# Issuing sixteen bias transfers in an earlier block, and counting pairs ahead of a step's state matmuls

## The chip, the cores and the metric

The kernel runs on one core of one Trainium2 chip. The metric is the device time of one execution in microseconds; the kernel before took 4055.74 us (median of three executions).

The engines are named as in the profile: TensorE (PE; its weight loads PEld), VectorE (DVE), ScalarE (ACT), GpSimd (POOL) and SyncE (SP), which here only issues DMA transfers. Each runs its own queue of instructions in order; they meet through semaphores: `wait_ge(sem, n)` holds the whole queue of an engine until the semaphore has reached n.

## What is computed

Two layers with a residual each: windowed attention with a position bias, and a mixture of experts whose router is a recurrent network.

```python
def attn(x, ...):                       # x: 8 x 512 x 128, 16 heads of 8, window K = 13
    q, k, v = split(x @ qkv_w.T + qkv_b)
    attn = einsum('bhld,bhlkd->bhlk', q, k[window]) + rpb[:, bidx]
    return (softmax(attn) @ v[window]) @ proj_w.T + proj_b

def ffn(x, ...):                        # 8 experts, 2 chosen; G = 1024
    h0 = x.mean(axis=1) @ ctx_w.T + ctx_b
    def step(h, xw_t):                  # 512 steps, for 8 sequences at once
        hw = h @ gru_w_hh.T             # 8 x 1024 by 1024 x 3072
        r = sigmoid(xr + hr); z = sigmoid(xz + hz); n = tanh(xn + r * hnn)
        return (1.0 - z) * n + z * h
    routing = l2norm(all h, per expert) # 8 parts of 128 of each h
    scores = (1 - cos(x @ expr_w.T, routing)) * (1 + penalty)
    # the two best experts of each token, their weights by softmax, plus a shared expert
x = x + layernorm(attn(layernorm(x)))
x = x + layernorm(ffn(layernorm(x)))
```

`rpb` is the position bias, 16 heads by 25 values. Each token takes 13 neighbouring values of each head; near the ends of a sequence the 13 are shifted.

## The kernel before

The program is a chain of blocks (`with nc.Block()`), in each of which every engine has its own list of work.

The **first block** (lines 135 to 220) loads and turns the small weights. SP issues the weight loads (line 143), eight loads of x (147), the projection bias, `qkv_bias` and `ctx_bias` (149 to 152), and then waits for the last eleven of these on `in_ready`. ScalarE waits for the same semaphore before its last instruction (line 220). VectorE has no work in it.

The **second block** (336 to 621) is the attention. A software pipeline runs over the 8 sequences: while one is scored (step s), the one before is multiplied with its values (v), and the one before that is normed (c). SP begins it with the transfers that build `bias_win`, the bias of each token laid out by partition: four for the four groups of 128 tokens (line 342, most rows, each a broadcast of the same 13 values of 16 heads) and twelve of one row each for the shifted windows at the ends (347). Each adds 16 to `bias_in`. Behind them SP issues the loads of `w_ih` (349) and `w_hh` (300). VectorE waits for all sixteen once, in the first step that scores, ahead of line 422, which adds the bias to the scores.

Then come blocks that turn `w_hh` and `w_ih` into two float16 parts each (to 715) and prepare the first state (to 940).

The **recurrence** is the block from line 1090 to 1364: 512 steps, written out in 32 tiles (n) of 16 steps (k). In one step TensorE does token products (`token_share`, `token_n`, line 1157: 8 or 16 matmuls), expert products in even steps (825), and the state products (`state_share`, 1149: 128 matmuls of 384 columns on 32-column tiles). These are split in two halves of the state: 32 for bank half 0 and 16 for bank half 1 on the first half of the state, then 32 and 48 on the second. VectorE and ScalarE turn each half of the result into a new half of the state; `to_low` (line 1278) writes it into `h_parts` and frees TensorE by `h_ready`. VectorE runs step k's part behind TensorE's step k.

The routing of the tokens rides along, two tiles late. For tile n-2 VectorE does one part of `route` at the end of each of the steps 2 to 10 (n >= 2): dots, ranks, the chosen experts; part 8, in step 10, writes `picked_16` (line 982) and raises `routed` to 18(n-2) + 13. `count_pairs` on TensorE waits for exactly this value and counts the picks by two matmuls with 8 columns (1005, 1006). In steps 12 to 14 VectorE reads the counts (parts 9 to 11).

Of the kernel before, what the change touches and what calls it, by code (L numbers as in the profile page):

```python
# [14 lines left out]
P = 128  # L15
# [3 lines left out]
def sandwich(nc, x, qkv_w, qkv_b, rpb, proj_w, proj_b, w_ih, w_hh, expr_w, ctx_w, ctx_b,  # L19
             gate_w, up_w, down_w, sgate_w, sup_w, sdown_w, out):  # L20
    B, L, C = x.shape
    HEADS = rpb.shape[0]
    K = (rpb.shape[1] + 1) // 2
    NS = K // 2
# [3 lines left out]
    TPS = L // P  # L28
# [27 lines left out]
    with ctx:  # L56
        def sb(name, shape, dt=F32):
            return ctx.enter_context(nc.sbuf_tensor(name, shape, dt))

        def sem(name):  # L60
            return ctx.enter_context(nc.semaphore(name))
# [42 lines left out]
        bias_win = sb("bias_win", [P, TPS, HEADS, K])  # L104
# [21 lines left out]
        bias_in = sem("bias_in")  # L126
# [8 lines left out]
        with nc.Block() as block:  # L135
            @block.sync
            def _(sp):
                for n, (q, parts, _) in enumerate(small):
                    if n >= 2:
                        sp.wait_ge(raw_tr, n - 1)  # L140
                    at = 0
                    for w, m in parts:
                        sp.dma_start(raw[q][:, at * P:(at + m) * P].rearrange("p (m k) -> p m k", m=m),
                                     w.rearrange("(m p) k -> p m k", p=P)).then_inc(raw_in[q], 16)
                        at += m
                for b in range(B):
                    sp.dma_start(x_all[:, b * TPS:(b + 1) * TPS, :],
                                 x[b].rearrange("(t p) c -> p t c", p=P)).then_inc(in_ready, 16)
                sp.dma_start(proj_bias[:, :], bass.AP(tensor=proj_b.tensor, offset=0, ap=[[0, P], [1, C]])).then_inc(in_ready, 16)
                sp.dma_start(qkv_bias[:, :], qkv_b.rearrange("(n p) -> p n", p=P),  # L150
                             allow_slow_non_contiguous=True).then_inc(in_ready, 16)
                sp.dma_start(ctx_bias[:, :], ctx_b.rearrange("(c p) -> p c", p=P),
                             allow_slow_non_contiguous=True).then_inc(in_ready, 16)


                sp.wait_ge(in_ready, 16 * (3 + B))

            @block.gpsimd
# [177 lines left out]
        with nc.Block() as block:  # L336
            @block.sync
            def _(sp):

                for t in range(TPS):  # L340
                    lo, hi = (NS if t == 0 else 0), (P - NS if t == TPS - 1 else P)
                    sp.dma_start(bias_win[lo:hi, t, :, :],
                                 bass.AP(tensor=rpb.tensor, offset=NS, ap=[[0, hi - lo], [2 * K - 1, HEADS], [1, K]])
                                 ).then_inc(bias_in, 16)
                for n in range(NS):
                    for row, t, col in ((n, 0, 2 * NS - n), (P - NS + n, TPS - 1, NS - 1 - n)):
                        sp.dma_start(bias_win[row:row + 1, t, :, :], rpb[:, col:col + K].unsqueeze(0)).then_inc(bias_in, 16)
                for g in range(3):
                    sp.dma_start(raw[1][:, g * G:(g + 1) * G].rearrange("p (m k) -> p m k", k=C),
                                 ih_rows[:, g * GM:(g + 1) * GM, :]).then_inc(max_in[1], 16)  # L350
                load_hh(sp, 0, 0).then_inc(max_in[0], 16)

                def store(b):
                    sp.wait_ge(x2_done, b + 1)
                    sp.dma_start(x2_dram[bass.ds(b, 1)].rearrange("b (t p) c -> p (b t) c", p=P), x2).then_inc(x2_stored, 16)
                    sp.wait_ge(xn2_done, b + 1)
                    sp.dma_start(xn2_dram[bass.ds(b, 1)].rearrange("b (t p) c -> p (b t) c", p=P), xn2).then_inc(xn2_stored, 16)

                with sp.Fori(0, B - 1) as b:
                    store(b)  # L360
                    sp.wait_ge(max_read, b + 1)
                    load_hh(sp, 0, b + 1).then_inc(max_in[0], 16)
                sp.wait_ge(max_read, GM)
                load_hh(sp, 0, 0).then_inc(rec_in[0], 16)
                store(B - 1)
# [435 lines left out]
        wrap_read = sem("wrap_read")  # L801
# [200 lines left out]
        def count_pairs(pe, m):  # L1002

            pe.wait_ge(routed, ROUTE * m + 13)
            nc.tensor.matmul(count_place(m)[:, 0:NEXP], count_16[:, 0, :], picked_16[:, :], start=True, stop=True)
            nc.tensor.matmul(count_place(m)[:, NEXP:2 * NEXP], count_16[:, 1, :], picked_16[:, :], start=True,
                             stop=True).then_inc(counted_ps, 1)
# [82 lines left out]
        with nc.Block() as block:  # L1090
# [51 lines left out]
            @block.tensor  # L1142
            def _(pe):
                def state_share(k, half, chunks):
                    q = k % 2
                    for c in chunks:
                        for s in range(2):
                            for j in range(4):
                                last = nc.tensor.matmul(psum[32 * j:32 * j + 32, bank_of(k, half), 0:3 * P], h_parts[:, q, c, :],  # L1149
                                                        w_hh_s[:, s, half, 4 * c + j, :, :].rearrange("p g r -> p (g r)"),  # L1150
                                                        start=False, stop=(c == CH - 1 and s == 1), skip_group_check=True)
                    return last

                def token_products(columns, place):
                    for s in range(2):
                        for j in range(4):
                            last = nc.tensor.matmul(psum[32 * j:32 * j + 32, columns, 0:2 * P], x_now[:, :],  # L1157
                                                    w_ih_s[:, s, j, place:place + 2, :].rearrange("p g r -> p (g r)"),
                                                    start=(s == 0), stop=False, skip_group_check=True)
                    return last  # L1160

                def token_share(k, half):

                    return token_products(bank_of(k, half), 2 + 2 * half)

                def token_n():

                    token_products(XN_BANK, 0).then_inc(xn_ps, 1)

                pe.wait_ge(x_staged, 1)  # L1170
                token_n()
                token_share(0, 1)

                def step(n, k):
                    q = k % 2
                    t1 = n * SP_T + k + 1
                    if q == 0:
                        pe.wait_ge(bank_free[0], t1)
                        token_share(k, 0).then_inc(x_used, 1)
                        e = k // 2 - EXPR_FROM  # L1180
                        if e == 0:
                            pe.wait_ge(tile_staged, n + 1)
                            pe.wait_ge(expr_read, n + 1)
                        last = expr_products(e % NEXP)
                        if e == -1:
                            last.then_inc(expr_ps, 1)
                    else:
                        pe.wait_ge(x_staged, n * PAIRS + k // 2 + 2)
                        pe.wait_ge(xn_read, n * PAIRS + k // 2 + 1)
                        token_n()  # L1190
                        token_share(k + 1, 1)

                    pe.wait_ge(h_ready[0], t1)
                    pe.wait_ge(hi_ready[0], t1)
                    state_share(k, 0, range(0, HALF))
                    pe.wait_ge(bank_free[1], t1)
                    state_share(k, 1, range(0, EARLY))
                    pe.wait_ge(h_ready[1], t1)
                    pe.wait_ge(hi_ready[1], t1)
                    state_share(k, 0, range(HALF, CH)).then_inc(gates_ps[0], 1)  # L1200
                    state_share(k, 1, range(EARLY, CH)).then_inc(gates_ps[1], 1)
                    if k == 11 and n >= 2:
                        pe.wait_ge(wrap_read, n + 2)
                        count_pairs(pe, n - 2)
                    if k == 0:

                        pe.wait_ge(kept, n * SP_T + 2)
                        pe.wait_ge(wrap_read, n + 1)
                        if n >= 3:
                            pe.wait_ge(routed, ROUTE * (n - 3) + 15)  # L1210
                        state_products(pe).then_inc(tile_ps, 1)

                over_tiles(step)

            @block.vector
# [759 lines left out]
```

## Time and profile before

| what | value |
|---|---|
| three executions | 4047.99, 4055.74, 4079.34 us |
| the profiled execution: device time | 4047.99 us |
| its span in the profile | 4046.2 us |
| TensorE busy | 3765.3 us, 93% |
| VectorE busy | 2983.9 us, 74% |
| ScalarE busy | 1776.9 us, 44% |
| GpSimd busy | 327.5 us, 8% |
| mean granted clock of TensorE | 0.973 of full |

The profile is one execution. A row of a timeline gives the start in us from the start of the span, the time in us, the engine, the line of the kernel, the operation, what it writes and reads, and the number of instructions merged in it; in brackets stands the idle time of the engine before it and what ended that. The granted clock is 1.00 at TensorE's full clock of 2.4 GHz and 0.50 at 1.2 GHz. "issue" is time in which an engine waited for nothing that the profile shows.

### The profile page before, as it was taken

To read this page: it belongs to the slowest core of one execution; us is meant where nothing else is said; L and a number is where in the kernel's file an instruction comes from. 1 tells how busy PE (TensorE), PEld (TensorE's weight loads), DVE (VectorE), ACT (ScalarE), POOL (GpSimd) and SP (SyncE) were. 2 spreads that over 40 slices of the span, in tenths; PEclk is the share of its full clock that TensorE was granted. 3 is DMA by queue.
4 is the path that set the end of the run, shared out by engine and by line. 5 is a ranking of instruction groups with operands and counts; after the bars stand their busy time and mean duration, and the time that the engine had idled before them with its cause. 6 is when DMAs were issued, how large, how long until landed. Compare 5 with 4: busy or idle time off the path is not lost. (4 is left out here: it accounts for less than half of the span.)

```text
span 4046.2 us, 180937 instructions
## 1 busy us (share of the span) xinstructions
PE 3765.3 (93%) x76068; PEld 2597.2 (64%) x76068; DVE 2983.9 (74%) x14310; ACT 1776.9 (44%) x6271; POOL 327.5 (8%) x621
## 2 busy tenths in 40 slices
PE   6999478999999999999999999999999999999885
PEld 5677345666666666666666666666666666666553
DVE  4878645777777777777777777777777777777645
ACT  1211333444444444444444444444444444444434
POOL 2111000000000000000000000000000000000134
PEclk9979689999999999999999999999999999999898
DMA  2111498000000000000000000000000000000223
GB/s 70 30 38 60 148 155 36 3 6 6 6 6 6 6 6 6 6 6 6 6 6 6 6 6 6 6 6 6 6 6 6 6 6 6 6 6 5 67 56 99
DMA packets 153885, 94.68 MB, mean 23 GB/s; under 512 B 51748, under 2 KB 144676, under 8 KB 153092
## 3 DMA queue, kind: packets, MB, share of 16 engines
q1 hardware_dynamic: 148548, 73.97, 9.3%
q8 instruction: 595, 9.75, 1.0%
q0 software_dynamic: 4544, 9.35, 0.7%
q14 instruction: 198, 1.62, 0.1%
HBM read 49.82 MB, written 33.46 MB: 21 GB/s over the span
## 5 line engine op out<-in xcount | busy, mean ns | idle before, releaser
L1149 PE MATMUL psum<-room,h_parts 128*32 128x384 f16 x65536 | 2836.6, 327 | 79.3 <-DVE h_parts L1278 45.5
L1149 PEld LDWEIGHTS psum<-room,h_parts 128*32 128x32 f16 x65536 | 1864.0, 97 | 964.1 <-DVE h_parts L1278 275.4
L1240 DVE STREAM_TRANSPOSE turned<-psum 128x128 f32<-128x128 f32 x1024 | 311.5, 304 | 575.4 <-PE psum L1149 575.0
L1342 ACT ACTIVATE r_by<-gates 128x32 f32<-128x32 f32 x1024 | 255.3, 249 | 926.9 <-DVE gates L1219 926.9
L1266 DVE TENSOR_TENSOR_SCAN state<-w_by,h_terms 128x128 f32<-128x128 f32 x1024 | 434.9, 425 | 141.4 <-ACT h_terms L1348 1.5
L1351 ACT ACTIVATE h_parts<-state 128x32 f16<-128x32 f32 x1024 | 282.5, 276 | 502.9 <-DVE state L1266 502.9
L841 DVE CUSTOM_DVE_ANT_0 products<-routes 128x128 f32<-128x128 f32 x1855 | 479.5, 271 | 3.7 <-PEq L1090 1.9
L1258 DVE TENSOR_TENSOR_SCAN pre_n<-r_by,n_terms 128x96 f32<-128x96 f32 x1024 | 366.4, 358 | 24.5 <-ACT r_by L1342 4.1
L1219 DVE TENSOR_TENSOR gates<-turned 128x32 f32<-128x32 f32 x2048 | 363.0, 177 | 0.0
L1250 DVE STREAM_TRANSPOSE n_terms<-psum 128x128 f32<-128x128 f32 x1024 | 332.0, 324 | 0.0
L1348 ACT ACTIVATE h_terms<-pre_n 128x32 f32<-128x32 f32 x1024 | 270.2, 264 | 121.8 <-DVE pre_n L1258 5.2
L1345 ACT ACTIVATE w_by<-gates 128x32 f32<-128x32 f32 x1024 | 269.4, 263 | 79.4
L1243 DVE STREAM_TRANSPOSE turned<-psum 128x128 f32<-128x128 f32 x1024 | 296.7, 290 | 0.0
L1157 PE MATMUL psum<-w_ih_s,x_now 128*32 128x256 f16 x6160 | 266.6, 275 | 11.9 <-POOL x_now L1109 8.7
L1109 POOL COPY x_now<-xs_room 128x32 f16<-128x32 f16 x257 | 78.9, 307 | 2378.6 <-PE psum L1157 2369.9
L1278 DVE SCALAR_TENSOR_TENSOR h_parts<-state 128x32 f16<-128x32 f32 x1024 | 217.5, 212 | 17.6
L1157 PEld LDWEIGHTS psum<-w_ih_s,x_now 128*32 128x32 f16 x6160 | 172.3, 97 | 56.7 <-POOL x_now L1109 8.9
L1360 ACT COPY history<-h_parts 128x128 f16<-128x128 f16 x512 | 159.5, 312 | 59.2 <-ACT h_parts L1351 8.0
L1361 ACT ACTIVATE h_terms<-state 128x64 f32<-128x64 f32 x512 | 165.4, 323 | 0.0
L841 DVE DVE_READ_ACCUMULATOR2_ANT gram_now<- 128x1 f32 x1855 | 153.7, 83 | 0.0
L1362 ACT COPY h_terms<-state 128x64 f32<-128x64 f32 x512 | 153.4, 300 | 0.0
L546 PEld LDWEIGHTS psum<-head_of,room 128*128 128x128 f32 x832 | 119.4, 224 | 29.1 <-issue 22.5
(225 smaller groups left out, 2777.6 us busy)
## 6 DMA issues: line engine op xcount, KB each, us to landing
xs_room<-in_L_ffn_gru_w_hh_dram SPq DMA_DIRECT2D x16, 1536.0 KB, 6.9
pairs_scratch<-zero_row SPq DMA_DIRECT2D x1, 17280.0 KB, 113.2
room<-pairs_scratch SPq DMA_DIRECT2D x78, 64.5 KB, 1.8
bias_win<-xn_scratch SPq DMA_DIRECT2D x64, 64.0 KB, 2.3
room<-outs_scratch SPq DMA_DIRECT2D x32, 128.0 KB, 2.4
room<-in_L_attn_x_dram SPq DMA_DIRECT2D x8, 256.0 KB, 5.4
x_scratch<-room SPq DMA_DIRECT2D x8, 256.0 KB, 2.3
xn_scratch<-room SPq DMA_DIRECT2D x8, 256.0 KB
```

Of the source, the lines that this page charges most:

```text
L841: return nc.vector.tensor_tensor_reduce(products[:, k % 4, :], a, b_, 1.0, 0.0, ALU.mult, ALU.add, gram_now[:, e, k:k + 1])
L1149: last = nc.tensor.matmul(psum[32 * j:32 * j + 32, bank_of(k, half), 0:3 * P], h_parts[:, q, c, :], w_hh_s[:, s, half, 4 * c + j, :, :].re ...
L1157: last = nc.tensor.matmul(psum[32 * j:32 * j + 32, columns, 0:2 * P], x_now[:, :], w_ih_s[:, s, j, place:place + 2, :].rearrange("p g r -> ...
L1219: return nc.vector.tensor_tensor(gates[:, half, g, :], by_part[:, :, 2 * q + 1], by_part[:, :, 2 * q], ALU.subtract)
L1240: nc.vector.transpose(turned[:, half, 0, :], gate_bank(k, half, 0)).then_inc(r_turned[half], 1)
L1243: nc.vector.transpose(turned[:, half, 1, :], gate_bank(k, half, 1)).then_inc(z_turned[half], 1)
L1250: nc.vector.transpose(n_terms[:, :, here, 0:2].rearrange("p q k s -> p k q s"), gate_bank(k, half, 2)).then_inc(bank_free[half], 1)
L1258: nc.vector.tensor_tensor_scan(row(pre_n[:, half, :, :]), row(r_by[:, half, :, :]), row(n_terms[:, q, here, :]), 0.0, ALU.mult, ALU.add).t ...
L1266: nc.vector.tensor_tensor_scan(row(state[:, here, :]), row(w_by[:, half, :, :]), row(h_terms[:, here, :]), 0.0, ALU.mult, ALU.add).then_in ...
L1345: nc.scalar.activation(w_by[:, half, :, 2], gates[:, half, 1, :], ACT.Sigmoid, scale=by_neg_unscale).then_inc(w_done[half], 1)
L1348: nc.scalar.activation(h_terms[:, here, 0], pre_n[:, half, :, 2], ACT.Tanh, scale=by_unscale).then_inc(n_done[half], 1)
L1351: nc.scalar.activation(part(h_parts[:, 1 - q, half * HALF:(half + 1) * HALF, :], 2 * (1 - q) + 1), by_chunk(state[:, here, 3]), ACT.Copy, ...
```

## The change

Two pieces of code move; nothing is added or taken away.

The sixteen transfers into `bias_win` move from the start of the second block to the first block, behind the load of `ctx_bias` and ahead of SP's wait on `in_ready`. Their semaphore and its wait ahead of line 422 stay as they are.

`count_pairs` with its waits moves from the end of step 11, behind all state products, to the middle of that step: behind the token products, ahead of the waits for the new state and the state products of the same step.

```diff
@@ first block, SP @@
+                for t in range(TPS):
+                    lo, hi = (NS if t == 0 else 0), (P - NS if t == TPS - 1 else P)
+                    sp.dma_start(bias_win[lo:hi, t, :, :],
+                                 bass.AP(tensor=rpb.tensor, offset=NS, ap=[[0, hi - lo], [2 * K - 1, HEADS], [1, K]])
+                                 ).then_inc(bias_in, 16)
+                for n in range(NS):
+                    for row, t, col in ((n, 0, 2 * NS - n), (P - NS + n, TPS - 1, NS - 1 - n)):
+                        sp.dma_start(bias_win[row:row + 1, t, :, :], rpb[:, col:col + K].unsqueeze(0)).then_inc(bias_in, 16)
                 sp.wait_ge(in_ready, 16 * (3 + B))
@@ second block, SP: the same nine lines are taken out @@
...
@@ recurrence, TensorE @@
                         pe.wait_ge(xn_read, n * PAIRS + k // 2 + 1)
                         token_n()
                         token_share(k + 1, 1)
+                        if k == 11 and n >= 2:
+                            pe.wait_ge(wrap_read, n + 2)
+                            count_pairs(pe, n - 2)
 
                     pe.wait_ge(h_ready[0], t1)
                     pe.wait_ge(hi_ready[0], t1)
...
                     state_share(k, 0, range(HALF, CH)).then_inc(gates_ps[0], 1)
                     state_share(k, 1, range(EARLY, CH)).then_inc(gates_ps[1], 1)
-                    if k == 11 and n >= 2:
-                        pe.wait_ge(wrap_read, n + 2)
-                        count_pairs(pe, n - 2)
                     if k == 0:
```

## Rows read from the trace of the kernel before

**Rows 1.** The page: the span, and the costliest group of instructions (busy, mean ns).

```profile
span 4046.2 us, 180937 instructions
...
L1149 PE MATMUL psum<-room,h_parts 128*32 128x384 f16 x65536 | 2836.6, 327 | 79.3 <-DVE h_parts L1278 45.5
```

**Rows 2.** One stretch: length, busy PE, PEld, DVE, ACT, POOL, clock, DMA, GB/s.

```profile
1300.00:1400.00 100.00, 98.57 (x2302) 67.36 (x2298) 77.97 (x411) 48.33 (x182) 4.72 (x12) 1.00 0.02 6
```

**Rows 3.** Timeline of TensorE, steps 9 to 13 of one tile.

```profile
1327.14 5.52 PE L1149 MATMUL psum<-room,h_parts 128*32 128x384 f16 x128 [0.19 <-DVE h_parts L1278]
...
1338.62 0.62 PE L1157 MATMUL psum<-w_ih_s,x_now 128*32 128x256 f16 x16
1339.44 5.52 PE L1149 MATMUL psum<-room,h_parts 128*32 128x384 f16 x128 [0.19 <-DVE h_parts L1278]
1344.89 0.18 PE L1005 MATMUL psum<-picked,count 128*128 128x8 f16 x1
...
1345.03 0.40 PE L1157 MATMUL psum<-w_ih_s,x_now 128*32 128x256 f16 x8
...
1345.78 5.38 PE L1149 MATMUL psum<-room,h_parts 128*32 128x384 f16 x128
...
1351.80 1.49 PE L1149 MATMUL psum<-room,h_parts 128*32 128x384 f16 x32 [0.20 <-DVE h_parts L1278]
```

**Rows 4.** Timeline of VectorE at the end of step 10 of that tile.

```profile
1339.12 0.19 DVE L1278 SCALAR_TENSOR_TENSOR h_parts<-state 128x32 f16<-128x32 f32 x1
...
1341.11 0.23 DVE L1278 SCALAR_TENSOR_TENSOR h_parts<-state 128x32 f16<-128x32 f32 x1
...
1341.66 0.16 DVE L982 TENSOR_TENSOR picked<-spread 128x8 f16<-128x8 f32 x1
```

**Rows 5.** Timeline of SP's issues; the fourth row is one of the third's twelve.

```profile
13.30 0.49 SPq L152 DMA_DIRECT2D ctx_bias<-in_L_ffn_ctx_b_dram  x1
17.95 11.62 SPq L342 DMA_DIRECT2D bias_win<-in_L_attn_rpb_dram  x4
29.61 16.69 SPq L347 DMA_DIRECT2D bias_win<-in_L_attn_rpb_dram  x12
...
29.61 9.34 SPq L347 DMA_DIRECT2D bias_win<-in_L_attn_rpb_dram  x1
...
46.34 2.62 SPq L349 DMA_DIRECT2D xs_room<-in_L_ffn_gru_w_ih_dram  x3
```

**Rows 6.** Timeline of the first 60 us: ScalarE and VectorE.

```profile
17.49 0.20 ACT L220 ACTIVATE qkv_bias<-qkv_bias 128x1 f32<-128x1 f32 x1 [5.08 <-DMA ctx_bias<-in_L_ffn_ctx_b_dram]
...
17.99 0.87 DVE L309 BATCH_NORM_STATS2 stats<-room 128x6 f32<-128x128 f32 x4 [17.99 <-PEq L135]
...
53.35 1.56 DVE L422 TENSOR_TENSOR room<-psum,bias_win 128x832 f32<-128x832 f32 x1 [14.16 <-PE psum L546]
```

**Rows 7.** Waits of SP's queue: us in total, times, longest.

```profile
SPq L135 <- DMA ctx_bias<-in_L_ffn_ctx_b_dram: 3.7, 1, 3.7
```

**Rows 8.** Timeline of TensorE, first tiles: after the first, two later, the last of ten stalls.

```profile
540.69 0.40 PE L1157 MATMUL psum<-w_ih_s,x_now 128*32 128x256 f16 x2 [3.18 <-issue]
...
604.61 5.59 PE L1149 MATMUL psum<-room,h_parts 128*32 128x384 f16 x90 [2.35 <-issue]
...
614.14 6.25 PE L1149 MATMUL psum<-room,h_parts 128*32 128x384 f16 x108 [2.41 <-issue]
...
675.89 5.09 PE L1149 MATMUL psum<-room,h_parts 128*32 128x384 f16 x77 [2.12 <-issue]
```

**Rows 9.** Stretches around four of these stalls; columns as in rows 2.

```profile
537.50:547.00 9.50, 6.32 (x74) 3.22 (x75) 3.07 (x16) 3.19 (x10) 0.50 (x2) 0.64 1.18 158
...
576.50:584.00 7.50, 4.54 (x102) 3.01 (x105) 3.76 (x19) 1.82 (x7) 0.31 (x1) 1.00 1.17 245
...
602.20:609.00 6.80, 4.45 (x70) 2.50 (x72) 1.91 (x10) 1.20 (x5) 0.00 (x0) 0.75 1.17 165
...
621.50:628.50 7.00, 4.98 (x122) 3.65 (x124) 3.65 (x18) 2.29 (x9) 0.00 (x0) 1.00 0.62 93
```

More of the change, by code:

```diff
@@ L338, in _ @@
             def _(sp):
[L340 to L347, printed above, removed]
                 for g in range(3):
```

## The prediction

> **What bounds the kernel now.** I read the page first, for the busy shares, then TensorE's and VectorE's share in stretches of 100 us, then one pair of steps of the recurrence in order of time on both engines, and last the first 60 us with SP's queue. The span is 4046.2 us, and one line of TensorE, 1149, has 2836.6 us of it [rows 1]. From about 690 to 3750 us the kernel does nothing but the recurrence, and there TensorE is busy 98.57 us of each 100 at full granted clock, with VectorE at 78 [rows 2]. So what counts in that stretch is whatever keeps TensorE from its next matmul; VectorE's idle time is not the bound, but its results are what TensorE starts on.
>
> One pair of steps takes 1339.44 - 1327.14 = 12.30 us, 6.15 a step [rows 3]. A step is a loop: VectorE needs the first 80 of the 128 state matmuls, TensorE needs VectorE's new state half, and the rest of TensorE's work (48 state matmuls, 16 or 8 token matmuls, 2 expert matmuls in even steps) just fills the time between. In the odd step the slack is the 0.19 us before line 1149. TensorE has no other slack in the pair, so what a wait takes beyond that lengthens the pair by as much.
>
> At the start two things matter. All engines leave the first block together: ScalarE's last work there ends at 17.69 us, VectorE, which has no work in the block, starts at 17.99, and SP's next issue is at 17.95 [rows 5, 6]. SP itself was last in there, waiting 3.7 us for the transfer that it had issued at 13.30 [rows 5, 7]. And SP issues the sixteen bias transfers from 17.95 to 46.3 us, 11.62 us for four and 16.69 for twelve [rows 5]. It is blocked for most of it, one small transfer alone holding it until 38.95. Today that time is free: the only reader, line 422, starts at 53.35 us, released by TensorE, not by a transfer [rows 6].
>
> **Part A, the bias transfers.** No transfer is added or taken away; sixteen issues move ahead of SP's wait, and ahead of the end of the first block. What the move hides is SP's wait of 3.7 us [rows 7]. What it exposes is the issuing: the block can't end before SP reaches its end. SP finishes the issue of ctx_bias at 13.30 + 0.49 = 13.79 us. If the sixteen take as long as now, 46.30 - 17.95 = 28.35, SP is through at 42.14, and with the 0.4 us that lie between the end of SP's wait and the next block today (13.79 + 3.7 = 17.5, next start 17.95) the others start at about 42.55 instead of 17.99: 24.6 us late. That is the low end. The high end: at 13.8 us the loads of x are still in flight (ctx_bias, behind them, lands near 17.5), and if no bias transfer moves before that, the blocked part ends where it ends now, SP is through at 46.3 and the others are 28.7 us late. I take 26, since the queue is blocked by slow bias transfers and these start to move before the last load has landed, but not at once. Nothing hides it: VectorE, ScalarE and TensorE all begin the second block with the first norm, which waits for nothing but the block. The w_ih and w_hh loads, queued behind the bias today (46.34 us [rows 5]), come earlier against the work; nobody waits for them, so that brings nothing. The covered wait at line 422 stays covered.
>
> **Part B, the pair count.** The wait on `routed` and two small matmuls leave the end of step 11 and go ahead of its state matmuls, in 30 of 32 tiles (n from 2 to 31). First what is given back: with the count at its old place, the steps 11 and 12 take 1351.80 - 1339.44 = 12.36 us, against 12.30 without [rows 3]. So it costs 0.06 us now: the count holds the next tokens up, but the pause lets step 12 run its matmuls without a break (5.38 instead of 5.52).
>
> Then the new wait. `routed` reaches the wanted number when line 982 is done. This is the last thing that VectorE does in step 10: it starts at 1341.66 and ends at 1341.82, after both halves of the new state (ends 1339.31 and 1341.34) and two dot products [rows 4]. TensorE has its tokens done at 1338.62 + 0.62 = 1339.24 and today starts the state matmuls at 1339.44, 0.13 after the first half is there. With the same 0.13 the count starts at 1341.95. The count takes 1345.03 - 1344.89 = 0.14 on the queue, so the state matmuls start at 1342.09, 2.65 us late. All 128 now run without the break for the second half, which is there already: this step then takes 6.02, as the step that starts at 1345.78 does today [rows 3], and the next one 6.15. Step 13 therefore starts at 1342.09 + 6.02 + 6.15 = 1354.26 instead of 1351.80: 2.46 us a tile, over 30 tiles 73.8 us. Queued behind the waiting count are all matmuls of the step, and through them VectorE's next transposes and everything on ScalarE. No slack takes it up: the 0.19 us of an odd step is inside the sum.
>
> **The clock.** The stall leaves TensorE idle from 1339.24 to 1341.95, 2.7 us. Before shows such stalls in the same loop, with the same matmuls: ten between 537 and 676 us, of 2.0 to 3.7 us (while a 17 MB store and the code fetches share the transfer engines) [rows 8]. After seven of them the granted clock drops from full (2.4 GHz) to half (1.2 GHz), after three not; by length, four of six between 2.0 and 2.6 us, three of four longer ones. Two with a fall and two without are in [rows 9]. What a fall costs: after the stall that ends at 614.14, 108 matmuls take 6.25 us; 128 without a break take 5.38 at full clock, one 0.33 (327 ns [rows 1]), so 108 take 107/127 of (5.38 - 0.33) + 0.33 = 4.58, and the fall costs 1.67. After the one that ends at 604.61, 90 take 5.59 against 3.87: 1.72 [rows 3, 8]. I take 1.6, as a part may fall on matmuls with some slack. Two thirds of 30 stalls by 1.6 are 32 us. The ends: no fall 0, a fall each time 48.
>
> The Trainium skill, TensorE: Matmul & The Clock Gate, section Why this matters for your kernels, warns of idle gaps between bursts that are longer than this one. By that rule this stall would be short enough, and the 32 us would go. The trace speaks against leaning on it: four of six gaps below 2.6 us lost the clock here.
>
> **The sum** is 26 + 73.8 + 32 = 131.8, say 132. The profiled execution took 4048.0 us, 1.8 more than its span; that gives 4180. The three executions lie at 4048.0, 4055.7 and 4079.3, the profiled one being the fastest, so the median stands 7.7 higher. A new median falls between: I forecast 4184 us.
>
> **Rivals.**
> - Clock kept. The stalls of 2.7 us come after 2.5 us and more of dense matmuls each time, not in a stretch with other stalls. Then 26 + 74 = 100, some 4152. For it three of ten stalls, against it seven. 0.12.
> - Clock lost each time, or for twice as long, as after the stall from 537.5 us (clock 0.64 over 9.5 us [rows 9]). 26 + 74 + 48 to 90: 4200 to 4242. 0.10.
> - SP's late end costs nothing, since the other engines don't wait for SP at the end of the block. For it: ScalarE too leaves its last wait there at 17.49 us, so its time alone would explain the start at 17.95. Against it: SP is in the same block, and its own last wait ended just as late. Then 74 + 32: 4158. 0.07.
> - Not slower: the count's wait is met before TensorE asks, so that part B costs nothing. This would need line 982 to end before 1339.31, 2.5 us sooner than it does; if VectorE's step 10 ran that far ahead, only part A stays: 26 - 2 = 24, 4076, within 1%. Nothing in the rows speaks for it: line 982 stands behind line 1278 on the same engine. If part A too cost nothing, it would be no change at all. 0.03.
>
> **How the numbers follow.** The forecast has 0.68, with its own range 4165 to 4205 (part A 24.6 to 28.7, one half to nine tenths of the stalls with a fall, and the draw of the median). The range of 8 in 10 takes in the kept clock and the lower part of the always lost one: 4142 to 4224. It leaves out the last rival, the top of the second, and the odd mishap. A change of under 1% (40 us) can't be told from none. All cases but the last are more than 1% slower: slower 0.96, same 0.03, faster 0.01.
>
> **What would show it.** In the profile after: SP's bias issues start near 13.8 us and end near 43; VectorE's first work is near 43.5 instead of 17.99. Line 1005 starts 0.13 after line 982, in each of the 30 tiles, with TensorE idle about 2.7 us before it (80 us in all, charged to VectorE at line 982), and the state matmuls right behind. The step pair with the count takes 14.8 us, or 16.4 with a fall; the stretch from tile 2 on is some 106 us longer, with granted clock below 1.00 in about two thirds of the stretches that hold a count. Wrong I would be if VectorE's start stayed near 18 us (part A), if the pair took 12.3 us (part B), or if the clock stayed at 1.00 in all of them.

## The result, and the profile after

| | before | after |
|---|---|---|
| median of the executions timed with it | 4066.02 us (4) | 4172.15 us (4) |
| lowest and highest | 4047.99 to 4079.34 | 4159.22 to 4180.43 |
| the profiled execution | 4047.99 us | 4181.37 us |
| its span | 4046.2 us | 4179.6 us |

The kernel after takes 1.0261 times as long, 95% interval 1.0204 to 1.0319: 106 us more, with an interval of 83 to 130 us. The two profiled executions stand 133.4 us apart (that of the kernel after is not among the four of its median). That is more than the medians do; where the rest comes from is a step of its own below.

Part A first. The timeline of SP's issues and of the first work of VectorE, which answers to [rows 5, 6]:

```profile
13.07 0.49 SPq L152 DMA_DIRECT2D ctx_bias<-in_L_ffn_ctx_b_dram  x1
13.60 13.39 SPq L158 DMA_DIRECT2D bias_win<-in_L_attn_rpb_dram  x4
...
27.03 16.36 SPq L163 DMA_DIRECT2D bias_win<-in_L_attn_rpb_dram  x12
44.04 2.56 SPq L349 DMA_DIRECT2D xs_room<-in_L_ffn_gru_w_ih_dram  x3
...
44.08 0.87 DVE L317 BATCH_NORM_STATS2 stats<-room 128x6 f32<-128x128 f32 x4 [44.08 <-PEq L135]
```

SP issues the bias transfers from 13.60 to 43.39 us, and all engines enter the second block 0.65 us later, at 44.04. VectorE's first work comes at 44.08 instead of 17.99: 26.09 us late. ScalarE had passed its own wait at 17.16, so it was SP that everyone waited for. The first addition of the bias, line 422, starts at 79.45 instead of 53.35, later by the same 26.1.

Part B, the timeline of TensorE in a tile without and in one with a fall of the clock, which answers to [rows 3]:

```profile
882.18 0.62 PE L1157 MATMUL psum<-w_ih_s,x_now 128*32 128x256 f16 x16
885.52 0.17 PE L1005 MATMUL psum<-picked,count 128*128 128x8 f16 x1 [2.71 <-DVE picked L982]
885.54 0.17 PE L1006 MATMUL psum<-picked,count 128*128 128x8 f16 x1
885.68 5.38 PE L1149 MATMUL psum<-room,h_parts 128*32 128x384 f16 x128
...
891.69 5.53 PE L1149 MATMUL psum<-room,h_parts 128*32 128x384 f16 x128
...
897.85 4.38 PE L1149 MATMUL psum<-room,h_parts 128*32 128x384 f16 x100 [0.19 <-DVE h_parts L1278]
```

```profile
987.18 0.17 PE L1005 MATMUL psum<-picked,count 128*128 128x8 f16 x1 [2.71 <-DVE picked L982]
...
987.31 6.76 PE L1149 MATMUL psum<-room,h_parts 128*32 128x384 f16 x128
...
994.72 5.54 PE L1149 MATMUL psum<-room,h_parts 128*32 128x384 f16 x128
```

And VectorE ahead of the first of the two, which answers to [rows 4]:

```profile
882.67 0.19 DVE L1278 SCALAR_TENSOR_TENSOR h_parts<-state 128x32 f16<-128x32 f32 x1
...
884.65 0.23 DVE L1278 SCALAR_TENSOR_TENSOR h_parts<-state 128x32 f16<-128x32 f32 x1
...
885.21 0.16 DVE L982 TENSOR_TENSOR picked<-spread 128x8 f16<-128x8 f32 x1
```

TensorE could start on the first state half at 882.67 + 0.19 + 0.13 = 882.99; it starts at 885.68, since the count stands in front and its input is ready at 885.37. That is 2.69 us late. In the first tile, step 11 then takes 891.69 - 885.68 = 6.01 us; in the second 994.72 - 987.31 = 7.41, because the 128 matmuls need 6.76 us instead of 5.38. The stretches of 10 us around the counts of these two tiles (columns as in [rows 2]):

```profile
882.00:892.00 10.00, 7.29 (x176) 5.15 (x168) 5.74 (x31) 3.26 (x14) 0.31 (x1) 1.00 0.01 2
983.50:993.50 10.00, 7.29 (x154) 4.26 (x146) 4.51 (x26) 2.83 (x11) 0.00 (x0) 0.83 0.01 2
```

A mean clock of 0.83 over ten microseconds is 3.4 us at half clock. Twelve of the thirty counts have it, eighteen keep 1.00. The first and the thirtieth count, first in the kernel before, then in the kernel after:

```profile
848.35 0.18 PE L1005 MATMUL psum<-picked,count 128*128 128x8 f16 x1
...
3727.93 0.18 PE L1005 MATMUL psum<-picked,count 128*128 128x8 f16 x1
```

```profile
885.52 0.17 PE L1005 MATMUL psum<-picked,count 128*128 128x8 f16 x1 [2.71 <-DVE picked L982]
...
3854.97 0.17 PE L1005 MATMUL psum<-picked,count 128*128 128x8 f16 x1 [2.71 <-DVE picked L982]
```

Over 29 tiles this is 99.30 us a tile before and 102.40 after. TensorE's waits in total:

```profile
PE psum L1005 <- DVE picked L982: 81.3, 30, 2.7
PE psum L1149 <- DVE h_parts L1278: 38.9, 190, 0.6
```

The rest of the 133.4 us sits mostly in the attention. The additions of the bias mark its sequences. In the kernel after:

```profile
79.45 1.56 DVE L422 TENSOR_TENSOR room<-psum,bias_win 128x832 f32<-128x832 f32 x1 [14.16 <-PE psum L546]
139.17 1.58 DVE L422 TENSOR_TENSOR room<-psum,bias_win 128x832 f32<-128x832 f32 x1 [8.06 <-PE psum L546]
180.76 1.59 DVE L422 TENSOR_TENSOR room<-psum,bias_win 128x832 f32<-128x832 f32 x1 [1.85 <-PE psum L546]
223.67 1.60 DVE L422 TENSOR_TENSOR room<-psum,bias_win 128x832 f32<-128x832 f32 x1 [1.85 <-PE psum L546]
282.39 1.58 DVE L422 TENSOR_TENSOR room<-psum,bias_win 128x832 f32<-128x832 f32 x1 [6.67 <-PE psum L546]
```

Two of these distances are 59.7 and 58.7 us, the others 41.6 and 42.9. In the kernel before the first was 45.25 (from 53.35 us [rows 6]), and only one was 58.7:

```profile
98.60 1.58 DVE L422 TENSOR_TENSOR room<-psum,bias_win 128x832 f32<-128x832 f32 x1 [3.24 <-PE psum L546]
...
183.13 1.60 DVE L422 TENSOR_TENSOR room<-psum,bias_win 128x832 f32<-128x832 f32 x1 [1.85 <-PE psum L546]
241.81 1.58 DVE L422 TENSOR_TENSOR room<-psum,bias_win 128x832 f32<-128x832 f32 x1 [6.67 <-PE psum L546]
```

In a long one TensorE runs at half clock for more than half of the time. The first of the stretches below lies mostly in the first long sequence of the kernel after, the second behind it (columns as in [rows 2]):

```profile
100.00:150.00 50.00, 49.57 (x226) 41.26 (x224) 25.08 (x53) 4.79 (x7) 9.30 (x10) 0.62 0.00 1
150.00:190.00 40.00, 37.68 (x241) 28.72 (x239) 31.23 (x83) 8.36 (x12) 9.31 (x10) 1.00 0.05 14
```

So the two profiles differ by one such sequence. The account of the spans: the start 26.1; the attention 14.6 (the next block's first matmul is 40.75 us later, 478.1 against 437.3); the blocks up to the recurrence -2.4 (its first matmul at 562.3 against 524.0); the recurrence 94.2 (from its first to its last state matmul 3322.5 us against 3228.3); what follows it 0.9. Together 133.4.

### The profile page after: what moved, and what is told of

Read it like the earlier page. It is cut to its first block and busy times, and to the rows that moved or that the text cites. A ratio compares the mean times of both kernels' runs of the same rounds, so it can differ in the third digit from the quotient of the medians.

```text
span 4179.6 us, 180937 instructions
## 1 busy us (share of the span) xinstructions
PE 3793.9 (91%) x76068; PEld 2618.1 (63%) x76068; DVE 2983.3 (71%) x14310; ACT 1775.9 (42%) x6271; POOL 329.1 (8%) x621
## 5 line engine op out<-in xcount | busy, mean ns | idle before, releaser
L1278 DVE SCALAR_TENSOR_TENSOR h_parts<-state 128x32 f16<-128x32 f32 x1024 | 218.5, 213 | 17.6
```

## The experiments

Eight kernels were run, each against the kernel before on the same chip. Single executions of these kernels scatter by up to 50 us (the kernel before from 4045 to 4089 us in one set), so each is read by its stages first.

**a_only: part A alone.**

```diff
+  (first block) the sixteen bias transfers ahead of SP's wait
   sp.wait_ge(in_ready, 16 * (3 + B))
...
-  (second block) the same sixteen
```

> Part A alone: the sixteen bias issues in the first block, the count at its old place. Theory (the block waits for SP): VectorE's first work at 44 us as in the profile after (44.08), against 17.99 before, and nothing of it comes back: +26 us, about 4048 + 26 = 4074 for a run whose attention holds as many half-clock stretches as the profile before (one). Each further such stretch adds about 14.5 us (58.7 us between two additions of the bias instead of about 43), whatever the kernel. Rival (the move shifts the attention into a bad place, so that it costs more than 26 there): the attention's first and last additions are more than 26 us later, and two half-clock stretches every time. The recurrence keeps 99.3 us a tile in both theories.

Measured: 4089.53 us against 4062.28, ratio 1.0064 (1.003 to 1.0098), so the medians are 27 us apart. The profiled execution was a long one, 4117.7 us, with its first addition of the bias at 79.37 and three long sequences; the tile took 99.30 us, as before. The medians speak for the 26 us alone: had the move brought a further long sequence every time, they would lie 41 us apart or more, just outside the interval of 12 to 40 us. The fastest executions (4072.58 against 4045.32) are 27 us apart too.

**b_only: part B alone.**

```diff
                         token_share(k + 1, 1)
+                        if k == 11 and n >= 2:
+                            pe.wait_ge(wrap_read, n + 2)
+                            count_pairs(pe, n - 2)
...
-                    if k == 11 and n >= 2:
-                        pe.wait_ge(wrap_read, n + 2)
-                        count_pairs(pe, n - 2)
```

> Part B alone: the count ahead of the state matmuls of step 11, the bias issues at their old place. Theory (wait plus clock): the first block ends at 18 us, each of 30 tiles takes 101.6 to 102.0 us without a fall of the clock and 103.3 with one, some 12 to 20 of the 30 with one; together 93 to 106 us over before, and the count starts 0.13 us after line 982 with 2.7 us of idle time ahead. Rival (the wait alone): 74 us, no tile above 102.

Measured: 4158.03 us against 4062.28, ratio 1.0263 (1.0213 to 1.0314), 96 us between the medians. The tile takes 3832.92 - 863.44 over 29, 102.40 us, as in the whole change, and again 12 of 30 counts lose the clock: the same twelve as in the whole change, the 2nd, 5th, 7th, 10th, 12th, 16th, 18th, 20th, 22nd, 24th, 27th and 29th. The waits of TensorE are the same too:

```profile
PE psum L1005 <- DVE picked L982: 81.4, 30, 2.7
```

The two parts add up: 26 at the start and 3.10 a tile appear in the whole change as in its halves.

**b_fill: the same wait with TensorE kept busy.** This kernel computes 88 matmuls more in each of 30 tiles, whose result nobody reads.

```diff
                         token_share(k + 1, 1)
+                        if k == 11 and n >= 2:
+                            pe.wait_ge(wrap_read, n + 2)
+                            for _ in range(11):
+                                ... 8 token matmuls into psum bank 4, columns 0 to 255
+                            count_pairs(pe, n - 2)
```

> As part B alone, with 88 token matmuls more in step 11, ahead of the count, written to a bank that nobody reads at that time (their result is not used): they fill some 2.3 of the 2.7 us in which TensorE is idle, and wait for nothing new. Theory (the clock falls because TensorE idles there): the granted clock stays at full in all 30 tiles, each takes 99.3 + 2.46 = 101.8, in all +74 us over before. Rival (the fall has another cause, or none of the loss is the clock's): as many tiles with a fall as in part B alone and the same time.

```profile
944.08 2.59 PE L1197 MATMUL psum<-w_ih_s,x_now 128*32 128x256 f16 x88
946.99 0.17 PE L1005 MATMUL psum<-picked,count 128*128 128x8 f16 x1 [0.33 <-DVE picked L982]
```

```profile
839.00:849.00 10.00, 9.67 (x274) 7.51 (x269) 5.31 (x31) 3.26 (x13) 0.00 (x0) 1.00 0.01 3
943.50:953.50 10.00, 9.67 (x262) 7.53 (x256) 5.75 (x31) 3.25 (x14) 0.31 (x1) 1.00 0.01 3
```

The idle time ahead of the count shrinks from 2.71 to 0.33 us, and all thirty stretches keep the full clock. The tile takes (3797.17 - 845.33) / 29 = 101.79 us. So of the 3.10 us a tile, 101.79 - 99.30 = 2.49 are the wait, which is here unchanged, and 102.40 - 101.79 = 0.61 are the clock; over 12 falls in 29 tiles this is 1.47 us a fall. The median, 4130.87 us, ratio 1.0211 (1.0152 to 1.027), lies 27 us below that of b_only, but there are only four executions of each and their times overlap; the stages, 0.61 a tile, give 18. By the stages, then, 88 matmuls of useless work make each tile faster.

**b_early_route: the input of the count made a step earlier.**

```diff
   (with the edit of b_only)
-                    if n >= 2 and 2 <= k <= 10:
-                        route(dve, n - 2, k - 2)
+                    if n >= 2 and 1 <= k <= 9:
+                        route(dve, n - 2, k - 1)
```

> As part B alone, but VectorE does the nine route parts one step earlier, in steps 1 to 9 instead of 2 to 10, so that line 982 is done a whole step (6.15 us) before TensorE asks. Theory (it is the wait for line 982 that costs, not the place of the two matmuls): no idle time ahead of the count, no fall of the clock, the tile back at 99.3 us within 0.2: -2 to +5 us to before. Rival (two matmuls with 128-row weights ahead of the state products cost by themselves, by emptying the array): some tenths of a us in each tile, +6 to +15 us.

```profile
854.91 0.62 PE L1157 MATMUL psum<-w_ih_s,x_now 128*32 128x256 f16 x16
855.46 0.18 PE L1005 MATMUL psum<-picked,count 128*128 128x8 f16 x1
855.50 0.17 PE L1006 MATMUL psum<-picked,count 128*128 128x8 f16 x1
855.72 4.54 PE L1149 MATMUL psum<-room,h_parts 128*32 128x384 f16 x104
```

Line 982 is done at 852.40 us, 3.1 us before TensorE comes to the count (not a whole step, as was expected). The count keeps its new place, between the token matmuls and the state matmuls, where TensorE has 0.19 us of slack, and costs nothing: 99.17 us a tile ((3731.31 - 855.46) / 29), no idle time, 4062.85 us against 4062.28, ratio 1.0016 (0.9989 to 1.0044). The place was never the trouble; the wait was.

**b_half: the count after 48 of the 128 state matmuls.**

```diff
                     state_share(k, 1, range(0, EARLY))
+                    if k == 11 and n >= 2:
+                        pe.wait_ge(wrap_read, n + 2)
+                        count_pairs(pe, n - 2)
                     pe.wait_ge(h_ready[1], t1)
```

> The count in step 11 between the first 48 state matmuls and the wait for the second half of the state, the bias issues at their old place. Theory (the loss is the time from the state that TensorE would start on to the end of line 982, and the clock goes with long idle only): TensorE has 48 matmuls to do until 1341.41 in the time of the profile before and the count starts at 1341.95, so 0.5 us of idle time instead of 2.7, no fall of the clock, and some 0.4 us a tile: 99.7 us a tile, +12 us over before. Rival (a count ahead of any state matmuls costs the clock or 2.5 us by its place): 101.6 us and more a tile.

```profile
950.67 2.13 PE L1149 MATMUL psum<-room,h_parts 128*32 128x384 f16 x48 [0.19 <-DVE h_parts L1278]
953.20 0.17 PE L1005 MATMUL psum<-picked,count 128*128 128x8 f16 x1 [0.39 <-DVE picked L982]
...
953.37 2.95 PE L1149 MATMUL psum<-room,h_parts 128*32 128x384 f16 x68
```

0.39 us of idle time, full clock at all thirty counts, (3748.46 - 853.50) / 29 = 99.83 us a tile: 0.53 above before, 16 us over 30 tiles. A count ahead of most state matmuls thus costs neither the clock nor 2.5 us. The median says 12 (4069.59 against 4057.92, ratio 1.004, 1.0013 to 1.0067).

**a_small: only the twelve one-row transfers moved.**

```diff
+                for n in range(NS):
+                    for row, t, col in ((n, 0, 2 * NS - n), (P - NS + n, TPS - 1, NS - 1 - n)):
+                        sp.dma_start(bias_win[row:row + 1, t, :, :], ...).then_inc(bias_in, 16)
                 sp.wait_ge(in_ready, 16 * (3 + B))
```

> Of part A the twelve one-row transfers alone go into the first block; the four large ones stay at the head of the second. Theory (the large ones block the queue, the small ones cost 0.59 us each and a gap): SP is through with them at 13.8 + 12 x 0.66 = 21.7 us, so the second block starts at 22 instead of 18, +4 us; none of the twelve takes 9 us. Rival (each issue is slow by its number of short pieces or by what is in flight ahead of it): the twelve take 16 us there too and the block starts near 30.

```profile
13.82 8.54 SPq L158 DMA_DIRECT2D bias_win<-in_L_attn_rpb_dram  x12
23.02 11.75 SPq L345 DMA_DIRECT2D bias_win<-in_L_attn_rpb_dram  x4
34.81 11.39 SPq L349 DMA_DIRECT2D xs_room<-in_L_ffn_gru_w_ih_dram  x3
46.24 3.10 SPq L303 DMA_DIRECT2D xs_room<-in_L_ffn_gru_w_hh_dram  x1
```

The twelve take 8.54 us instead of 16.69, and the second block starts 5 us later than before (VectorE at 23.06), not 26. The blocked time has not gone: it now holds up the three loads of w_ih behind the large transfers, which take 11.39 us to issue instead of 2.62 [rows 5]. They are through at 46.20 us, 2.8 us sooner than before the change. One execution, 4064.07 us.

**a_split: part A, with the two transfers of 122 partitions cut.**

```diff
-                for t in range(TPS):
-                    lo, hi = (NS if t == 0 else 0), (P - NS if t == TPS - 1 else P)
+                for t, lo, hi in ((0, NS, 16), (0, 16, P), (1, 0, P), (2, 0, P), (3, 0, P - 16), (3, P - 16, P - NS)):
...
-                            dve.wait_ge(bias_in, 16 * (TPS + 2 * NS))
+                            dve.wait_ge(bias_in, 16 * (TPS + 2 + 2 * NS))
```

> Part A alone, but the two large transfers that cover 122 partitions are cut into one of 112 and one of 10 each. Theory (a transfer of 122 partitions is carried by few of the 16 transfer engines and so drains slowly, which blocks the queue: in the profile before the mean busy share of the 16 engines is 0.11 to 0.36 from 20 to 40 us): with 112 they are spread further, and SP is through well before 43 us, near 30. Rival (the count of 52-byte pieces, about 8,000, sets the time, whatever the cut): SP through at 43 to 44 us as in the profile after. The second block starts where SP is through.

```profile
13.67 13.26 SPq L157 DMA_DIRECT2D bias_win<-in_L_attn_rpb_dram  x6
26.98 7.62 SPq L162 DMA_DIRECT2D bias_win<-in_L_attn_rpb_dram  x12
...
35.28 0.88 DVE L316 BATCH_NORM_STATS2 stats<-room 128x6 f32<-128x128 f32 x4 [35.28 <-PEq L135]
```

Neither theory nor rival came in full. The same bytes, in two more transfers, have SP through at 34.60 us instead of 43.39, and the second block starts 0.64 us later. The small ones are no longer held, at 0.64 us each, but the large ones still take 13.26 us (13.39 in the profile after). So the shape of the two cut transfers held the queue for 8.8 us, and something that the cut doesn't touch holds it for the first 13. The x loads ahead are not most of it: in the kernel before all of them had landed when the four were issued, and these took 11.62 us all the same [rows 5]. Whether it is the number of 52-byte pieces wasn't tried. One execution, 4081.36 us.

**clear_early: a store moved out of the recurrence.** The stops of [rows 8] are not part of the change, but both kernels pay for them; this run was made to see whether they can be had back.

```diff
   (second block, SP, in the loop over the sequences)
                     load_hh(sp, 0, b + 1).then_inc(max_in[0], 16)
+                    clear_rows(sp, b * SLICE, SLICE)       # 38 of 270 rows of zeros
...
   (recurrence, SP)
-                sp.dma_start(pairs_dram.rearrange("(r p) c -> p r c", p=P)[:, :, 0:C],
-                             zero_row[:, :].unsqueeze(1).to_broadcast([P, ALL_ROWS // P, C])).then_inc(cleared_rows, 16)
...
-                pool.wait_ge(cleared_rows, 16 * 3)
+                pool.wait_ge(cleared_rows, 16 * (B + 2))
```

> The kernel before, but the 17 MB of zeros for pairs_scratch are written during the attention, in seven slices of 38 rows behind the w_hh loads and one of 4, not at the start of the recurrence. Both kernels lose some 57 us in the first tile of the recurrence, where TensorE stands still between 0.9 and 4.8 us a dozen times with nothing to wait for in the profile, while that store runs; the steady tile takes 99.3. Theory (fetches of instructions wait behind the store): the first tile shrinks towards 99.3 us by a good part of the 57, half of it at least, about 4020 to 4030 in all. Rival (the stops come from the two stores of 4-byte tags that follow it, or from the first pass through new code): the tile keeps its 150 us, and the time is that of before, or more if the slices delay the attention's stores.

TensorE's waits from the start of the recurrence (524 us) to 690 us, in the kernel before:

```profile
PE psum L1149 <- issue: 31.2, 13, 4.8
PE psum L1157 <- issue: 3.2, 1, 3.2
```

and in this one, where the recurrence starts at 563 us:

```profile
PE psum L1154 <- issue: 6.3, 2, 4.8
PE psum L1162 <- issue: 4.1, 1, 4.1
```

Fourteen stops of 34.4 us become three of 10.4. The first tile, from its first matmul on `history` (line 818, here 825) to that of the next tile, takes 683.33 - 569.60 = 113.7 us instead of 680.92 - 530.48 = 150.4. Some 10 us are given back ahead of the recurrence: from the last addition of the bias to the first state matmul it is 160.6 us here and 148 to 152 in the nine other profiles. The median is 4024.52 us against 4057.92, ratio 0.9918 (0.9894 to 0.9941). This is the fastest of the kernels here, 33 us below the kernel before. So the store makes most of the stops. That what it holds up are fetches of instructions is not shown; the profile names no cause.

## Why the prediction was right, and where its sizes were off

- **The block waits for SP.** Right: 26.09 us against the 26 taken, between the bounds of 24.6 and 28.7. The step from SP's end to the next block was 0.65 us, not 0.4. a_only shows that nothing of it comes back, and a_small and a_split show that the start follows SP's last issue wherever that is. The rival in which SP's late end costs nothing is out.
- **The wait on `routed`.** Right: forecast 2.46 us a tile, measured 2.49 by b_fill; 73.8 forecast, 74.8 measured over 30 tiles. The account of what the tile gives back, the missing break ahead of the second half, held to hundredths: the step took 6.01 us where 6.02 was taken. The last rival, the wait met in time, could be built only by moving the input (b_early_route), and then part B cost nothing.
- **The clock.** The mechanism was right, the size too large. The term was two thirds of 30 stalls by 1.6 us, 32 us; it measured 12 of 30 by 1.47, 18 us. The step that failed is the "two thirds": seven falls after ten stops in another stretch of the trace (four after the six shorter ones) were taken as the odds of this one, and 12 of 30 lies below the one half with which the range of the forecast began. The measured 0.4 is no chance to carry on either. Both kernels with the full gap lost the clock after the same twelve counts, never after two in a row, so one does not confirm the share of the other, and something regular in this loop picks them; no run shows what. The price of a fall, read from two such stops as 1.67 and 1.72 and taken as 1.6, was near. Neither the rival with the clock kept nor the one with the clock always lost came true. b_fill shows that it is the idle gap which causes the falls. The Trainium skill, TensorE: Matmul & The Clock Gate, section Why this matters for your kernels, warns only of gaps that are longer than these. Here it does not hold: twelve gaps of 2.71 us were each followed by a fall.
- **The sum.** Corrected by its terms, the change costs 26.1 + 74.8 + 17.6 = 118.5 us; 131.8 were forecast. The profiled executions differ by 133.4 and so seem to confirm the forecast to two microseconds, but this is luck: 14.6 of them are one more attention sequence at half clock, which the forecast did not have. The medians, 106 us apart with an interval of 83 to 130, agree with 118.5 and leave 132 just outside.
- **The time.** 4184 forecast, 4172.15 measured, inside 4142 to 4224. That only 12 us lie between them is in part luck: the sum was 26 us more than the medians' difference, and the 4052 it was added to stood 14 us below the 4066.02 measured beside the kernel after. The draw of the median was thought to be worth 4 us; the executions before scatter from 4034 to 4089 us over the three sets timed here, which a span of 4046.2 read once can't show.

## What to carry to other kernels

A wait put in front of the work that bounds a kernel costs the time from when that work could have started to when the awaited value is there, almost in full (2.49 of 2.69 us here), and a transfer issued ahead of a block's end costs its issue time if all engines leave the block together: for both, find the producer's last instruction and lay it beside the consumer's first. Before moving a consumer up, move its producer up; one step earlier made the same count free. Long idle gaps of TensorE can cost more than their length, so where a wait can't be avoided, a gap filled with other matmuls can be cheaper than an empty one (0.61 us a tile here).

## What the hardware showed that was not expected

- The attention runs at one of two speeds: 41.6 to 45.2 us a sequence with a mean clock of 0.90 to 1.00, or 57.2 to 59.8 us with one of 0.67 to 0.73, for the same instructions. The profiles hold from none to three long sequences (before one, after two, a_only three, b_fill none), and kernels with and without part A have them. At some 15 us each they are large enough for the scatter of 40 us between executions of one kernel. They are not all of it: the first two tiles of the recurrence, which only clear_early touches, took from 243 us (b_half) to 267 us (b_only). Only one execution of each kernel was profiled, and what tips a sequence wasn't tried.
- After the same 2.7 us of idle time the clock fell in 12 of 30 tiles, and in the same twelve in both kernels that had the full gap; it fell in none of 30 at 0.33 and at 0.39 us.
- A transfer can be held at issue for 9 us by those ahead of it in the queue, whatever its own size: one row of 832 bytes took 9.34 us in the kernel before, and none of the twelve did where the two of 122 partitions were cut or came later.
